# Building a graph's count matrix in visits of one tile of 128 edges instead of two

## What was changed

A group is now one tile of 128 edges. The one-hot buffers, which were one for each tile of the pair, are taken by the visit's parity, through a register. The window's number and the node in it are folded into one value per edge (`places`), so the mask `inside` goes. The first visit of a window starts the accumulation itself, without zero matmuls; so each window now has at least two groups. The table stays in SBUF and is read two windows at a time. GpSimd stores the sums in place of ScalarE. `phase_rest` is changed in the same way; it is skipped for this input.

```diff
-GT = 2
-GE = GT * P
+GE = P
 NG = -(-E // GE)
-    with eng.Fori(0, NWIN, BATCH * HALVES) as w0:
-        for half in range(HALVES):
-            first = bounded(nc, eng.snap(w0 + half * BATCH), NWIN - BATCH)
-            _, entries = nc.values_load_multi_w_load_instructions(
-                wins[:, bass.ds(first, BATCH)], engines=[eng.engine], min_val=0, max_val=256 * NG + NG,
...
+    with eng.Fori(0, NWIN, 2) as w0:
+        entries = window_entries(nc, eng, wins, bounded(nc, eng.snap(w0), NWIN - 2), 2)
+        for u, entry in enumerate(entries):
+            lo.set(entry & 511)
+            end.set(entry >> 9)
+            body(bounded(nc, eng.snap(w0 + u), NWIN - 1), u, lo.value, end.value)
...
+def window_entries(nc, eng, wins, first, count):
+
+    _, entries = nc.values_load_multi_w_load_instructions(
+        wins[0:1, bass.ds(first, count)], engines=[eng.engine], min_val=0, max_val=512 * NG + NG,
...
-            sp.dma_start(d["wins"].rearrange("a w -> w a"), tabi[:]).then_inc(stored, 16)
-            sp.wait_ge(stored, 16)
...
+            step(nc.vector.tensor_copy(d["wins"][:], tab_ps))
...
# phase_build, SyncE: the load of a visit
-                    to = ring[:, bass.ds(slot, 1), :, :].rearrange("p a j f -> p (a j) f")
-                    edges = edge_attr[bass.ds(start.value, GE), :].rearrange("(j p) f -> p j f", p=P)
+                    to = ring[:, bass.ds(slot, 1), :].rearrange("p a f -> p (a f)")
+                    edges = edge_attr[bass.ds(start.value, GE), :]
...
# VectorE
-                dve.wait_ge(hots[1], n.value)
-                for j in range(GT):
-                    nc.vector.tensor_scalar(inside[j][:], its[j][:], wins[:, bass.ds(w, 1)], None, ALU.is_equal).then_inc(ins_, 1)
-                dve.wait_ge(ins_, GT * (w + 1))
...
-                        nc.vector.tensor_scalar(hot_hd[:, j, :], codes[:], highs[j][:, at],
-                                                inside[j][:, at], ALU.is_equal, ALU.mult).then_inc(hots[j], 1)
+                    side = bass.ds(bounded(nc, dve.snap(now % 2), 1), 1)
+                    dve.wait_ge(counted, now)
+                    waited(dve, past_dve)
+                    nc.vector.tensor_scalar(hot_lo[:, side, :].rearrange("p a l -> p (a l)"), low[:], lows[:, at], None, ALU.is_equal)
+                    nc.vector.tensor_scalar(hot_hd[:, side, :].rearrange("p a c -> p (a c)"), codes[:], shifts[:, bass.ds(w, 1)],
+                                            places[:, at], ALU.add, ALU.is_equal).then_inc(hots, 1)
...
# TensorE
+            def visit(u, first):
+                now = n.value
+                slot = bounded(nc, pe.snap(now % SRING), SRING - 1)
+                side = bass.ds(bounded(nc, pe.snap(now % 2), 1), 1)
+                pe.wait_ge(hots, now)
+                waited(pe, past_pe)
+                left = hot_lo[:, side, :].rearrange("p a l -> p (a l)")
+                nc.tensor.matmul(cnt_ps[u][:, 0, :], left, hot_hd[:, side, 0:512].rearrange("p a c -> p (a c)"),
+                                 start=first, stop=True, skip_group_check=True)
+                nc.tensor.matmul(cnt_ps[u][:, 1, 0:KB * WIN - 512], left, hot_hd[:, side, 512:].rearrange("p a c -> p (a c)"),
+                                 start=first, stop=True, skip_group_check=True).then_inc(counted, 1)
...
-                nc.tensor.matmul(cnt_ps[u][:, 0, :], zero[:], zeroc[:], start=True, stop=False, skip_group_check=True)
...
+                visit(u, True)
+                with pe.Fori(pe.snap(lo + 1), end):
+                    visit(u, False)
```

More of the change, by code:

```diff
@@ L29 @@
 ROWS = KB * P
-GT = 2
-GE = GT * P
+GE = P
 NG = -(-E // GE)
-NQ = NG // 2
-NT = NG * GT
+NQ = -(-E // (4 * P))
+NT = NQ * 4
 TAIL = E - (NG - 1) * GE
@@ L82, in phase_index @@
         local = m.sb("local", [NQ, 512], I32)
[L83 to L86, removed]
+        gm = m.sb("gm", [NQ, 8])
+        spread = m.sb("spread", [NQ, 8, NQ])
+        first = m.sb("first", [NQ, NQ, 4])
+        last = m.sb("last", [NQ, NQ, 4])
         wcol = m.sb("wcol", [NQ, 1])
         ones = m.sb("ones", [NQ, NQ])
-        a = m.sb("a", [NQ, NQ, 2])
-        b = m.sb("b", [NQ, NQ, 2])
-        c = m.sb("c", [NQ, NQ, 2])
+        a = m.sb("a", [NQ, NQ, 4])
+        b = m.sb("b", [NQ, NQ, 4])
+        c = m.sb("c", [NQ, NQ, 4])
         tab = m.sb("tab", [NQ, 8])
-        tabi = m.sb("tabi", [NQ, 1], I32)
         cols_ps = m.ps("cols_ps", [P, 4, 512])
-        row_ps = m.ps("row_ps", [NQ, 4, NQ])
-        padded, loaded, consts, v, floats, bounds, tp, row, done, stored = (m.sem(n) for n in (
-            "padded", "loaded", "consts", "v", "floats", "bounds", "tp", "row", "done", "stored"))
+        row_ps = m.ps("row_ps", [NQ, 2, 512])
+        tab_ps = cols_ps[0:1, 1, 0:NQ]
+        padded, loaded, consts, v, floats, bounds, tp, row, done, turned = (m.sem(n) for n in (
+            "padded", "loaded", "consts", "v", "floats", "bounds", "tp", "row", "done", "turned"))
         block = ctx.enter_context(nc.Block())
@@ L105, in _ @@
                 sp.dma_start(ids[0:full, n, :], ap[0:full * 512].rearrange("(q e) -> q e", e=512)).then_inc(loaded, 16)
[L106 to L110 removed]
+                sp.dma_start(ids[full:NQ, n, 0:2 * GE], ap[full * 512:full * 512 + 2 * GE].rearrange("(q e) -> q e", q=1)).then_inc(loaded, 16)
+                sp.dma_start(ids[full:NQ, n, 2 * GE + SHIFT:3 * GE], ap[E - TAIL:E].rearrange("(q e) -> q e", q=1)).then_inc(loaded, 16)
         @block.gpsimd
@@ L115, in _ @@
             nc.gpsimd.memset(ids[:, 1, :], PADW).then_inc(padded, 1)
-            nc.gpsimd.iota(first[:], [[-2, NQ], [-1, 2]], base=NG, channel_multiplier=0,
+            nc.gpsimd.iota(first[:], [[-4, NQ], [-1, 4]], base=NG, channel_multiplier=0,
                            allow_small_or_imprecise_dtypes=True).then_inc(consts, 1)
-            nc.gpsimd.iota(last[:], [[2, NQ], [1, 2]], base=1, channel_multiplier=0,
+            nc.gpsimd.iota(last[:], [[4, NQ], [1, 4]], base=1, channel_multiplier=0,
                            allow_small_or_imprecise_dtypes=True).then_inc(consts, 1)
@@ L141, in _ @@
             step(nc.vector.tensor_copy(partf[:], part[:]))
+            step(nc.vector.scalar_tensor_tensor(out=partf[:, 3, :], in0=partf[:, 1, :], scalar=float(KB * WIN), in1=partf[:, 3, :],
+                                                op0=ALU.mult, op1=ALU.add))
             nc.vector.nop().then_inc(floats, 1)
[L143 to L146, removed]
+            w = partf[:, 1, :].rearrange("q (g e) -> q g e", g=4)
+            nc.vector.tensor_reduce(gm[:, 0:4], w, AX.X, ALU.min)
+            step(nc.vector.tensor_reduce(gm[:, 4:8], w, AX.X, ALU.max))
+            for n in range(8):
                 ins = nc.vector.tensor_scalar(spread[:, n, :], d["ident"][0:NQ, 0:NQ], gm[:, n:n + 1], None, ALU.mult)
@@ L150, in _ @@
             dve.wait_ge(tp, 1)
-            for n, to in enumerate((None, d["windows"], d["lows"], d["codes"])):
+            for n, to in ((0, d["dsts"]), (2, d["lows"]), (3, d["places"])):
                 for j in range(4):
[L154 to L157, removed]
+                    out = to[:].rearrange("p (q h) -> p q h", h=4)[:, :, j]
                     nc.vector.tensor_copy(out, cols_ps[:, n, j * NQ:(j + 1) * NQ])
@@ L160, in _ @@
             dve.wait_ge(consts, 4)
-            least = row_ps[:, 0:2, :].rearrange("w j q -> w q j")
-            most = row_ps[:, 2:4, :].rearrange("w j q -> w q j")
+            least = row_ps[:, 0, 0:4 * NQ].rearrange("w (j q) -> w q j", q=NQ)
+            most = row_ps[:, 1, 0:4 * NQ].rearrange("w (j q) -> w q j", q=NQ)
             nc.vector.tensor_scalar(a[:], least, wcol[:, 0:1], None, ALU.is_le)
@@ L171, in _ @@
             step(nc.vector.tensor_scalar(tab[:, 6:7], tab[:, 4:5], -1.0, float(NG), ALU.mult, ALU.add))
-            step(nc.vector.tensor_scalar(tab[:, 0:1], tab[:, 6:7], float(NG - 1), None, ALU.min))
-            step(nc.vector.tensor_scalar(tab[:, 6:7], tab[:, 0:1], 1.0, None, ALU.add))
+            step(nc.vector.tensor_scalar(tab[:, 0:1], tab[:, 6:7], float(NG - 2), None, ALU.min))
+            step(nc.vector.tensor_scalar(tab[:, 6:7], tab[:, 0:1], 2.0, None, ALU.add))
             step(nc.vector.tensor_tensor(tab[:, 1:2], tab[:, 6:7], tab[:, 5:6], ALU.max))
-            step(nc.vector.scalar_tensor_tensor(out=tab[:, 3:4], in0=tab[:, 1:2], scalar=256.0, in1=tab[:, 0:1],
+            step(nc.vector.scalar_tensor_tensor(out=tab[:, 3:4], in0=tab[:, 1:2], scalar=512.0, in1=tab[:, 0:1],
                                                 op0=ALU.mult, op1=ALU.add))
-            step(nc.vector.tensor_copy(tabi[:], tab[:, 3:4]))
             nc.vector.nop().then_inc(done, 1)
+            dve.wait_ge(turned, 1)
+            step(nc.vector.tensor_copy(d["wins"][:], tab_ps))
         @block.tensor
@@ L183, in _ @@
             pe.wait_ge(floats, 1)
-            for n in range(4):
+            for n in (0, 2, 3):
                 for j in range(4):
@@ L190, in _ @@
```

(149 more changed lines are left out.)

2 lines of the change are left out of this document (removed).

## The program it belongs to

```python
N_NODES, N_EDGES, D = 3125, 50000, 128
dst = minimum((3125 * uniform(...) ** 2.0).astype(int32), 99999)   # many edges at low nodes
src, dst = src[argsort(dst)], dst[argsort(dst)]

# inside the layers
s   = segment_sum(x[src], dst, num_segments=3125)       # = count matrix @ x
msg = concatenate([h[dst], h[src], e], axis=1) @ Wm.T + bm
a   = segment_sum(msg, dst, num_segments=3125) / denom  # needs segment_sum(e, dst)
```

## The kernel as it stood

| | |
|---|---|
| time, median of 3 runs (lowest, highest) | 2855.77 us (2854.61, 2861.99) |
| span of the profiled execution | 2854.7 us |
| edge loads in the trace, first to last | 46.69 to 684.44 us |
| `phase_build`, VectorE: one-hot of 800 columns (L339) | x586, mean 482 ns |
| `phase_build`, VectorE: one-hot of 128 columns (L338) | x586, mean 251 ns |
| `phase_build`, TensorE: zero matmul of 512 columns (L362) | x91, mean 419 ns |
| edge load (ring), each | 128.0 KB, 2.1 us to landing |

### Its profile

The page is one execution under the profiler, slowest core; times in us unless marked ns, Lnnn a source line. Parts: engine busy times, 40 slices in busy tenths (PEclk is TensorE's granted clock), DMA queues, the critical chain, the costliest instruction groups (busy, mean ns, idle before and its releaser), DMA issues. The chain is left out here.

```text
span 2854.7 us, 40237 instructions
## 1 busy us (share of the span) xinstructions
PE 2148.4 (75%) x8615; PEld 858.8 (30%) x8660; DVE 1797.1 (63%) x3656; ACT 811.4 (28%) x1577; POOL 791.4 (28%) x848
## 2 busy tenths in 40 slices
PE   3978787776678896866676667666660998997998
PEld 1333333332334463111111111111110454454544
DVE  4867666665678554888898889888983232333112
ACT  0122222223101011544554445445541111221000
POOL 1000000000000000477777777777776000000000
PEclk9999988888799797555555555555555999999999
DMA  1222212111311221000000000000001323222020
GB/s 33 82 71 61 62 54 60 53 55 39 124 55 55 78 65 43 7 16 19 19 19 16 19 19 18 18 19 19 18 18 20 99 63 98 61 64 68 24 64 22
DMA packets 206496, 129.86 MB, mean 45 GB/s; under 512 B 34312, under 2 KB 205578, under 8 KB 206424
## 3 DMA queue, kind: packets, MB, share of 16 engines
q1 hardware_dynamic: 176120, 114.32, 13.5%
q0 software_dynamic: 25600, 13.16, 2.8%
q10 hardware_dynamic: 4704, 1.61, 0.2%
HBM read 95.68 MB, written 33.32 MB: 45 GB/s over the span
## 5 line engine op out<-in xcount | busy, mean ns | idle before, releaser
L1357 POOL DMA_INDIRECT g_parts<-heads,at_rowno x800 | 773.2, 967 | 297.2 <-issue 254.7
L812 PE MATMUL g_agg<-g_AT,g_parts 128*128 (+1 forms) x3150 | 629.1, 360 | 48.4 <-PEq L877 37.3
L1401 PE MATMUL at_s_ps<-at_none,at_identb 128*128 128x448 bf16 x700 | 387.3, 553 | 326.9 <-ACT g_parts L1425 160.1
L812 PEld LDWEIGHTS g_agg<-g_AT,g_parts 128*128 128x128 bf16 x3150 | 312.0, 100 | 355.8 <-issue 42.9
L1402 PE MATMUL at_s_ps<-at_ajp,at_pick 12*128 12x448 bf16 x700 | 384.3, 549 | 0.0
L339 DVE TENSOR_SCALAR bd_hot_hd<-bd_codes,gi_codes,bd_inside 128x800 bf16<-128x800 int16 x586 | 282.3, 482 | 0.0
L370 PE MATMUL bd_cnt_ps<-bd_hot_hd,bd_hot_lo 128*128 128x512 bf16 x548 | 219.9, 406 | 53.5 <-DVE bd_hot_hd L339 41.8
L1401 PEld LDWEIGHTS at_s_ps<-at_none,at_identb 128*128 128x128 bf16 x700 | 73.9, 106 | 594.5 <-ACT g_parts L1425 241.9
L1425 ACT COPY at_S<-at_s_ps 128x448 f32<-128x448 f32 x350 | 168.4, 543 | 145.1 <-DVE at_idx L1518 96.4
L338 DVE TENSOR_SCALAR bd_hot_lo<-bd_low,gi_lows 128x128 bf16<-128x128 int16 x586 | 147.2, 251 | 77.4 <-DVE bd_inside L331 42.2
L376 PE MATMUL bd_seg_ps<-bd_ring,bd_hot_d 128*32 x1172 | 192.0, 289 | 0.0
(11 more groups left out here) (295 smaller groups left out, 2106.8 us busy)
## 6 DMA issues: line engine op xcount, KB each, us to landing
bd_ring<-in_edge_attr SPq DMA_DIRECT2D x293, 128.0 KB, 2.1
g_parts<-heads,at_rowno POOLq DMA_INDIRECT x800, 2.3
g_parts<-ptab SPq DMA_DIRECT2D x12, 672.0 KB, 6.4
ptab<-g_stage SPq DMA_DIRECT2D x14, 336.0 KB, 2.9
c_inv<-inv SPq DMA_DIRECT2D x14, 224.0 KB, 2.5
c_xT<-xT SPq DMA_DIRECT2D x14, 224.0 KB, 2.6
g_inv<-inv SPq DMA_DIRECT2D x14, 224.0 KB, 2.6
g_meT<-meT SPq DMA_DIRECT2D x14, 224.0 KB, 2.5
```

What stands on the lines that cost most here:

```text
L812: ins = nc.tensor.matmul(out, d["parts"][:, k, part, :], d["AT"][:, k, bass.ds(c * CH, CH)], start=(k == 0 and part == 0), stop=(k == KB - ...
L1357: nc.gpsimd.indirect_dma_start(G[:, k, :], None, heads, bass.IndirectOffsetOnAxis(ap=rowno[:, k:k + 1], axis=0)).then_inc(q[f"gath{half}"] ...
L1401: nc.tensor.matmul(s_ps[n % 4][:, 0:CH], identb[:], none[:, cols], start=True, stop=False)
```

## On the chip

The kernel now needs 9.5% more time.

The changed kernel took 3128.77 us (median, 3125.02 to 3130.16), the kernel before 2857.64 us on the same chip: 1.0955 times as long, 95% interval 1.0940 to 1.0971, or 271 us more. The forecast had the direction, but its 3025 us and even its upper bound of 3110 us are too low.

A forecast was written before the change was run, and what follows sets the result against it. SyncE's sequencer was taken to bound the count-matrix stage: 488 x 1.58 = 771 us, plus 49 table reads at 1 us and 15 us of turns, 835 against 638. Net +170 to +190 us: 3025 us, range 2930 to 3110.

The forecast's parts named there:

- More visits, each with the same register work, wait and branch in SyncE: Count-matrix stage: visits grow from 293 to 488, each still 1.58 us in SyncE's loop, 771 us.
- The table in SBUF and the window turns at 64 us together: Count-matrix stage: 49 table reads from SBUF at 1 us each, plus some 15 us for window turns.
- One old read from DRAM costs 5.6 us over the loop: Stage before the change: a batch of table entries shows as 7.20 us between issues; 14 batches make 79 us.
- SyncE sets the pace, and its waits for TensorE vanish, as TensorE's work per visit halves: Count-matrix stage: SyncE's sequencer sets most of it; the 102.5 us of waits for TensorE go, leaving 835 us.
- The work saved on VectorE and TensorE lies off the path: Count-matrix stage: 17% less tile work, no zero matmuls or masks; savings on these engines lie off the path.
- The net: Whole kernel: +197 us for the stage, -8 us at the start, about +170 to +190 us.
- The strongest way to the other side: SyncE's edge loads: 1.58 us is queue time for 256 rows and halves; kernel near 2660 us; chance of faster 0.12.

## Afterwards

### Why the prediction was right in its direction and too low

The main cause first. The change made 488 visits of 293, and a visit has a floor that doesn't shrink with its tiles. With nearly all work of VectorE and TensorE taken out and every instruction kept, the stage still took 806.5 us, 1.66 us a visit, at the pace of SyncE's loop and table reads. With visits of two tiles again and the other parts of the change kept, the stage took 567.3 us and the kernel 2782.55 us, against 913.0 us and 3128.77 us with one tile. So one tile costs 346 us. Even at its floor the stage would be 239 us longer (806.5 - 567.3): that much is the number of visits. The other 107 us (913.0 - 806.5) are what VectorE and TensorE need above the floor, with TensorE's products at half the rate that most of them had before.

- *More visits, each with the same register work, wait and branch in SyncE: right.* The forecast counted 488 visits, and the trace has 488. It gave them 1.58 us each in SyncE's loop; the loop took 1.53 us.
- *The table in SBUF and the window turns at 64 us together: the sum came near, its two terms didn't.* Taking 487 loops of 1.53 us (745 us) from the 806.5 us of the stage with hardly any work leaves 62 us. But one read of the table takes SyncE 474 ns (median), not the 1 us of the forecast: 23 us for 49 reads in place of 49, so some 39 us are left for the turns and the rest, in place of 15. That the two errors cancel is luck.
- *One old read from DRAM costs 5.6 us over the loop: misread.* The forecast took a distance of 7.20 us between two loads at 667.61 and 674.81 us as SyncE's own read. SyncE's last read of the table began at 651.8 us; that gap holds a wait of 5.3 us for TensorE, which is also in the 102.5 us of waits. The two steps of a read take 3.9 us, 55 us for 14 and not 79. Of the measured 637.8 us that leaves some 19 for the window turns, which the sum left out; that its 643 us came near is luck again.
- *SyncE sets the pace, and its waits for TensorE vanish, as TensorE's work per visit halves: this step failed.* Those waits were 108.5 us after the change (102.5 before, and 49.1 with the change but visits of two tiles). 745 + 62 + 108.5 = 915 us, against the 913.0 measured and the 835 forecast: the missing 78 us of the stage are this term, less the 26 us by which 488 loops of 1.58 us were too long. With the edge loads taken out of SyncE's loop the kernel took 3131.8 us, no less. SyncE's loop is only the next floor, at 806.5 us. The reason given for the step failed with it: in the stretch from 60 to 90 us TensorE was busy for 29.41 us before, in which SyncE issued 19 loads, so 1.55 us a visit, and for 24.27 us after, for 70 products, four a visit, so 1.39 us. It did not halve.
- *The work saved on VectorE and TensorE lies off the path: mostly wrong as a reason.* Their work and their waits for each other took the stage 106.5 us above SyncE's floor. VectorE stopped in 379 of the 488 visits until the last one was summed, because the destination's one-hot has one buffer; two buffers moved the wait to TensorE's counts and gave nothing (3140.5 us), with a branch added in TensorE's visit. Several sequences of nearly the same length, 1.53 us in SyncE and 1.7 to 1.8 us in TensorE and VectorE, stand side by side, so loosening one shows the next.
- *The net: trimmed without a price.* The forecast's own sum gave 197 - 8 = 189 us more; its 3025 us took about 170, for register work saved, which no row showed. The stage did start earlier, by 5.5 us in place of 8.
- *TensorE's products got slower, which the forecast left out.* The rate is part of why a visit of half the tiles did not take half of TensorE's time.

Two views of the product for the edge sums show this, first the kernel before, then the kernel after (duration in ns, least, median, most):

```profile
L376 PE MATMUL bd_seg_ps<-bd_ring,bd_hot_d x1172: 272/273/423, 53.6 to 700.2; 128*32 x196
```

```profile
L373 PE MATMUL bd_seg_ps<-bd_ring,bd_hot_d x976: 414/421/423, 47.1 to 968.5; 128*32 x196
```

Before, the median pass took 273 ns, after, every one took 414 ns or more. Two of these passes start 0.215 us apart after and 0.109 us before, half the rate; the product of 512 columns went from 390 to 586 ns (medians). The lines below, of the kernel before, hold two visits of two tiles at the slow rate and two at the fast one, four passes each:

```profile
402.19 1.06 PE L376 MATMUL bd_seg_ps<-bd_ring,bd_hot_d 128*32 x4
...
404.63 1.06 PE L376 MATMUL bd_seg_ps<-bd_ring,bd_hot_d 128*32 x4
...
406.64 0.62 PE L376 MATMUL bd_seg_ps<-bd_ring,bd_hot_d 128*32 x4
...
409.15 0.62 PE L376 MATMUL bd_seg_ps<-bd_ring,bd_hot_d 128*32 x4
```

At the slow rate a visit of two tiles keeps TensorE busy for 2.44 us, from 402.19 to 404.63; a visit of one tile at the same rate took 1.73 us, from 93.16 to 103.52 us, when every slot for edge loads was in use. So at equal rate half the tiles did make a visit shorter, by 0.7 us. It doesn't show in the means, 1.94 us with two tiles and 1.87 with one, because the kernel with two tiles ran mostly at the fast rate (median pass 273 ns) and the one with one tile never did.

The table of stretches has the same 30 us of both, the kernel before first (length, busy time and instructions of each engine, granted clock, DMA share, GB/s):

```profile
60.00:90.00 30.00, 29.41 (x161) 11.56 (x159) 26.50 (x100) 2.35 (x4) 0.00 (x0) 1.00 0.28 84
```

```profile
60.00:90.00 30.00, 24.27 (x70) 6.83 (x70) 15.59 (x52) 0.00 (x0) 0.00 (x0) 1.00 0.15 44
```

The granted clock is 1.00, the level of 2.4 GHz, in both, so that column doesn't tell this slowing apart. The Trainium skill, "TensorE: Matmul & The Clock Gate", Part 1, says that the array's clock is halved by default and released by sustained activity; the distances between the passes agree with a halved clock, the granted clock in the row doesn't, and no run here settles which of the two holds.

No run brought the fast rate back in visits of one tile, so its price is not known, but it has a bound. With TensorE's products cut to 64, 32 and 16 columns and VectorE's work kept, they took 0.21 to 0.22 us each, less than full ones at the fast rate (0.27 to 0.39 us), and the stage still took 806.6 us. So, as an estimate from these runs, the fast rate alone could give back at most the 106 us down from 913.0, less than half of the 275 us by which the stage grew.

The strongest way to the other side, that the 1.58 us were the queue's time for 256 rows and would halve, did not happen: 128 rows took 1.53 us.

The other parts of the change do pay: with the masks, the zero products and the table in DRAM gone and visits of two tiles kept, the kernel goes from 2857.69 to 2782.55 us.

### What to carry to other kernels

In a loop over data-dependent work that several engines run each with their own registers, count the visits and find the floor of one before the work in them: here 488 visits at 1.66 us make a stage of 806.5 us (487 of them from first to last load), more than the 567.3 us that the whole stage took with visits of two tiles, so 67% more visits could not pay for 17% fewer tiles. Compare the length of the same product in both kernels too, as half the work at half the rate takes as long. A loop that runs freely on one engine shows a floor of the stage, not its limit; ask in the same stretch whether its ring fills, and don't add a gap between issues to a list of waits before seeing that it isn't in it. Where several engines' sequences are nearly as long, the gain of loosening one ends at the next.

### What the runs showed of the hardware

Register work, branches and semaphore instructions show not only as distance between an engine's records: they have rows of their own under the queues. From the kernel after (duration in ns, least, median, most), the registers of the first product, the branch at the end of TensorE's visit, that of VectorE's, and the semaphore instructions of two queues:

```profile
L366 PEldq FUSED_REGOPS  x488: 103/105/141, 46.0 to 967.2; - x163
```

```profile
L381 PEldq COMPARE_BRANCH  x390: 74/208/242, 48.8 to 968.2; - x195
L336 DVEq COMPARE_BRANCH  x488: 50/56/75, 45.8 to 967.6; - x163
```

```profile
L1047 DVEq EVENT_SEMAPHORE  x1372: 21/21/99, 44.9 to 3115.1; - x196
L1047 PEldq EVENT_SEMAPHORE  x1074: 51/51/51, 41.0 to 967.8; - x179
```

The branch back takes TensorE's queue 208 ns in the median, on VectorE the one of the same loop takes 56 ns. The Trainium skill, "Advanced Engine Details and Errata", section Control Flow Timing, gives about 108 ns for compare-and-branch; TensorE's measured value is about twice that and VectorE's about half, and the measurement decides.

A read of two table entries from SBUF, and of seven from DRAM by way of a pointer (the kernel after, then before):

```profile
L242 SPq TENSOR_LOAD <-gi_wins x49: 468/474/680, 39.3 to 945.1; - x49
...
L242 DVEq TENSOR_LOAD <-gi_wins x49: 523/528/782, 43.2 to 957.9; - x49
```

```profile
L235 SPq TENSOR_LOAD <-wins_ptr x14: 995/1006/1164, 42.4 to 650.6; - x14
L235 SPq TENSOR_LOAD <-wins x14: 1827/2898/3022, 43.7 to 651.8; - x14
```

From DRAM the two steps take SyncE 3.9 us (1006 + 2898 ns), from SBUF 0.47 us.
